# Cross-attention and FFN layer: the rectified middle layer kept in its PSUM bank

## What was changed

ScalarE's rectified middle layer is written back over its own PSUM bank and no longer to SBUF. `hid_hi` and `hid_lo` are both made from the bank, and the bank counts as free for the next result once `hid_lo` is done (`hid_lo_done`), where it was free after the rectification (`hid_out`). The three `hid` tiles are gone, and with them ScalarE's waits for their reuse. The head-dimension-first row order is in both kernels.

```diff
-        hid = [sb(f"hid{i}", [P, 2, T]) for i in range(3)]
...
-                 ("k", "A", "C", k_out, 1), ("h0", "G", "B", hid_out, 4), ("h1", "G", "C", hid_out, 4),
-                 ("h2", "G", "A", hid_out, 4), ("h3", "G", "B", hid_out, 4), ("v", "A", "C", v_done, 1),
+                 ("k", "A", "C", k_out, 1), ("h0", "G", "B", hid_lo_done, 4), ("h1", "G", "C", hid_lo_done, 4),
+                 ("h2", "G", "A", hid_lo_done, 4), ("h3", "G", "B", hid_lo_done, 4), ("v", "A", "C", v_done, 1),
...
                 def hidden(i):
                     alone(act, act_passed, hid_mm, st.count("G", 4, i + 1))
-                    if i in (0, 3):
-                        alone(act, act_passed, hid_lo_done, st.count("G", 4, 0 if i == 0 else 1))
                     for u in range(2):
                         f = 2 * i + u
-                        ins = nc.scalar.activation(hid[i % 3][:, u, :], BANK_OF[f"h{i}"][:, u, :], ACT.Relu,
+                        ins = nc.scalar.activation(BANK_OF[f"h{i}"][:, u, :], BANK_OF[f"h{i}"][:, u, :], ACT.Relu,
                                                    bias=b1_col[:, f:f + 1])
                     ins.then_inc(hid_out, 1)
 
                 def hidden_hi(i):
                     alone(act, act_passed, hid_out, st.count("G", 4, i + 1))
                     alone(act, act_passed, f_mm, st.count("G", 1, 0))
-                    nc.scalar.activation(hid_hi[:, 2 * i:2 * i + 2, :], hid[i % 3][:, :, :], ACT.Copy).then_inc(hid_hi_done, 1)
+                    nc.scalar.activation(hid_hi[:, 2 * i:2 * i + 2, :], BANK_OF[f"h{i}"][:, :, :], ACT.Copy).then_inc(hid_hi_done, 1)
...
                 def hidden_lo(i):
                     alone(dve, dve_passed, hid_hi_done, st.count("G", 4, i + 1))
-                    nc.vector.tensor_tensor(hid_lo[:, 2 * i:2 * i + 2, :], hid[i % 3][:, :, :],
+                    nc.vector.tensor_tensor(hid_lo[:, 2 * i:2 * i + 2, :], BANK_OF[f"h{i}"][:, :, :],
                                             hid_hi[:, 2 * i:2 * i + 2, :].bitcast(fp32), ALU.subtract).then_inc(hid_lo_done, 1)
```

## What the kernel has to compute

```python
# x, ctx: [64, 128, 256]; mask: [64, 1, 1, 128]
v, k = ctx @ Wv + bv, ctx @ Wk + bk            # each to 16 heads of 16
q = layernorm(x) @ Wq + bq
energy = einsum('nqhd,nkhd->nhqk', q, k)
energy = where(mask == 0, -1e20, energy)
attn = softmax(energy / sqrt(16), axis=3)
x = x + einsum('nhqk,nkhd->nqhd', attn, v).reshape(...) @ Wo + bo
h = relu(layernorm(x) @ W1 + b1)               # [64, 128, 1024]
out = x + h @ W2 + b2
```

## Where the time went without the edit

| | before |
|---|---|
| time, median of 3 runs | 893.86 us (892.99 to 898.9) |
| profiled execution: its own time | 900.64 us |
| its span in the trace | 898.8 us |
| PE (TensorE matmul) busy | 817.1 us, 91% |
| DVE (VectorE) busy | 781.8 us, 87% |
| POOL (GpSimd) busy | 503.6 us, 56% |
| ACT (ScalarE) busy | 461.5 us, 51% |
| chain that ended last, by engine | PE 70%, DVE 14%, issue 6%, ACT 3% |

### Its profile

The page is one execution under the profiler, slowest core; times in us unless marked ns, Lnnn a source line. Parts: engine busy times, 40 slices in busy tenths (PEclk is TensorE's granted clock), DMA queues, the critical chain, the costliest instruction groups (busy, mean ns, idle before and its releaser), DMA issues.

```text
span 898.8 us, 27292 instructions
## 1 busy us (share of the span) xinstructions
PE 817.1 (91%) x9024; PEld 766.9 (85%) x9024; DVE 781.8 (87%) x1358; ACT 461.5 (51%) x839; POOL 503.6 (56%) x490
## 2 busy tenths in 40 slices
PE   4577999999999999999999999999999999999886
PEld 3467998889888888988888899888889988889886
DVE  6856999999999999999999999999999999998663
ACT  4233555565545556554555555456555544655442
POOL 5444576655556666555666655566565556655230
PEclk9677999999999999999999999999999999999999
DMA  7443444443334444334444433344443334434110
GB/s 244 132 132 97 139 137 127 138 145 110 116 123 135 125 136 145 111 117 120 135 125 136 147 113 115 118 135 125 136 148 114 115 117 134 125 107 121 48 49 24
DMA packets 106494, 110.41 MB, mean 123 GB/s; under 512 B 13664, under 2 KB 93408, under 8 KB 106208
## 3 DMA queue, kind: packets, MB, share of 16 engines
q1 hardware_dynamic: 103200, 109.23, 40.6%
q10 hardware_dynamic: 3264, 0.79, 0.4%
HBM read 32.91 MB, written 8.39 MB: 46 GB/s over the span
## 4 chain that ended last, share of the span: by engine, by line
PE 70%; DVE 14%; issue 6%; ACT 3%; DMA 1%; POOL 1%; DVEq 1%; ACTq 0%; POOLq 0%; SPq 0%
PE bank_A L693 23%; PE bank_B L693 16%; PE scores L707 12%; PE bank_C L693 10%; DVE hid_lo L570 6%; PE attn_ps L744 5%; DVE minus_max L550 4%; PE bank_C L754 2%; PE bank_A L754 1%; ACT hid L434 1%; DVE max_parts L555 1%; ACT hid_hi L441 1%; DMA q_rows<-max_rows 1%; PE attn_ps L725 1%; DMA denom<-attn_raw 1%
## 5 line engine op out<-in xcount | busy, mean ns | idle before, releaser
L419 ACT ACTIVATE probs<-scores 128x1024 f32<-128x1024 f32 x128 | 127.2, 1021 | 122.6 <-PE scores L707 122.6
L550 DVE TENSOR_REDUCE minus_max<-scores 128x8 f32<-128x1024 f32 x128 | 150.4, 1215 | 17.0 <-PE scores L707 16.2
L693 PE MATMUL bank_A<-w_hi,hid_lo 128*128 128x256 f32 x512 | 150.5, 294 | 8.8 <-DVE hid_lo L570 8.7
L570 DVE TENSOR_TENSOR hid_lo<-hid,hid_hi 128x512 fp32r<-128x512 f32 x128 | 143.4, 1155 | 9.2 <-ACT hid_hi L441 9.1
L693 PE MATMUL bank_A<-w_lo,hid_hi 128*128 128x256 f32 x512 | 143.0, 279 | 0.0
L693 PE MATMUL bank_A<-w_hi,hid_hi 128*128 128x256 f32 x512 | 142.9, 279 | 0.0
L337 POOL TENSOR_TENSOR q_rest<-q_rest,q_parts 128x512 f32<-128x512 f32 x32 | 37.4, 1170 | 185.1 <-ACT q_parts L460 185.1
L608 DVE RECIPROCAL denom<-denom 128x256 f32<-128x256 f32 x64 | 111.0, 1737 | 3.7 <-DMA denom<-attn_raw 3.7
L693 PEld LDWEIGHTS bank_A<-w_hi,hid_lo 128*128 128x128 f32 x512 | 96.1, 188 | 14.5 <-ACT hid L434 10.9
L693 PEld LDWEIGHTS bank_A<-w_lo,hid_hi 128*128 128x128 f32 x512 | 96.4, 188 | 0.0
L693 PEld LDWEIGHTS bank_A<-w_hi,hid_hi 128*128 128x128 f32 x512 | 96.0, 188 | 0.0
(11 more groups left out here) (115 smaller groups left out, 2550.5 us busy)
## 6 DMA issues: line engine op xcount, KB each, us to landing
q_rows<-q_parts SPq DMA_DIRECT2D x192, 128.0 KB, 2.4
k_rows<-k_parts SPq DMA_DIRECT2D x192, 128.0 KB
x_in<-in_x SPq DMA_DIRECT2D x32, 256.0 KB, 2.7
ctx_in<-in_ctx_t SPq DMA_DIRECT2D x32, 256.0 KB, 2.9
x_res<-in_x SPq DMA_DIRECT2D x32, 256.0 KB, 2.7
numer<-attn_raw SPq DMA_DIRECT2D x32, 256.0 KB, 2.4
denom<-attn_raw SPq DMA_DIRECT2D x32, 256.0 KB, 2.4
out<-x_bias SPq DMA_DIRECT2D x32, 256.0 KB, 2.2
```

Of the source, the lines that this page charges most:

```text
L419: nc.scalar.activation(probs[:, half * 8:half * 8 + 8, :], scores[half][:, :, :], ACT.Exp, scale=SCORE_SCALE).then_inc(probs_done, 1)
L550: nc.vector.tensor_reduce(minus_max[:, half * 8:half * 8 + 8], scores[half][:, :, :], axis=AX.X, op=ALU.max, negate=True).then_inc(max_don ...
L570: nc.vector.tensor_tensor(hid_lo[:, 2 * i:2 * i + 2, :], hid[i % 3][:, :, :], hid_hi[:, 2 * i:2 * i + 2, :].bitcast(fp32), ALU.subtract).t ...
L693: ins = nc.tensor.matmul(out_ap, lhs(a, k), rhs(b, k), start=first and n == 0, stop=last and n == len(runs) - 1)
```

## Measured

Run time went up by 9.6%.

The changed kernel takes 981.54 us (median of 4 runs, 978.02 to 982.47) where the kernel before takes 893.96 us: ratio 1.096, 95% interval 1.0911 to 1.1009. It is 87.6 us slower. The forecast was 923 us with a range up to 936.

What follows compares the result with a forecast made beforehand. The prediction took TensorE to pace the step, almost without gaps except behind VectorE's maxima. To the 894 us before it added 35 us for bank B's hold and took off 5 us: 923 us, range 905 to 936.

Steps and rivals of the forecast that it cites:

- The sum, 894 + 35 - 5: Whole kernel: 894 us before, plus 35 us of net TensorE hold over 30 steps, less 5 us elsewhere; forecast 923 us.
- Bank B is the one that matters, the product starts at 514.2: First product 3: bank B's hold until tile 0's hid_lo moves its start from 511.35 to 514.2, the maxima's transpose 1.6 us later.
- Net 1.15 us per step, +35 us: TensorE, 30 steps with both stages: 1.6 us later, about 0.45 us back from the second product's old wait.
- I take off 5 us: Splits and contention elsewhere: 5 us gained, as little of VectorE's saved time counts.
- The rival, that VectorE paces the step and the kernel ends near 872 us: Steady step: VectorE's 1.9 us saved outweighs 1.15 us of hold, 0.75 us over 30 steps; faster by over 1%: chance 0.08.

## Afterwards

### Why the forecast had the direction and the place right, and the size wrong

**The step that failed.** The sum, 894 + 35 - 5, had TensorE's waits only. It gave each matmul its old length, so the granted clock behind a stall stood in it at nothing, and that measured 27.6 us. It put the hold of bank B in front of first product 3 at 35 us, which measured 48.6; it had no term for the same bank's hold by tile 3 (10.5 us with the rest of the change); and it took off 5 us of which the runs show nothing. Together these are 27.6 + 13.6 + 10.5 + 5 = 57 of the 58.5 us between 923 and 981.5. The clock is the largest, but it isn't enough alone: with the clock kept up the changed kernel took 954.0 us, still above the range.

**The main cause.** The change lets a PSUM bank go only after VectorE's low-half split. The next product that needs bank B stands on TensorE ahead of the transpose of the maxima, and the split that frees the bank stands on VectorE behind the maxima. So TensorE stands still for about 2.6 us in each step, and in most of them the granted clock is down from 2.4 to 1.2 GHz for some 3 us when the work goes on. Two numbers show it. The hold alone, with one word changed in the kernel before and all data in SBUF, takes 970.8 us against 896.7 in the same comparison. The changed kernel with tile 0's split moved ahead of the maxima, and everything else kept, takes 902.1 us against 981.5.

**What the 87.6 us are made of**, by medians. To keep the clock up, first product 2 was computed twice into the same bank, which fills half of the stall:

| part | how | us |
|---|---|---|
| bank B held by tile 0, clock kept up | hold alone plus a repeated product in the stall: 943.5 - 894.9 | 48.6 |
| the rest of the change, clock kept up (a full-clock step grows by 0.45 us, by bank B held for tile 3) | changed kernel plus the repeated product: 954.0 - 943.5 | 10.5 |
| the granted clock | 981.5 - 954.0 | 27.6 |

The parts add up to 981.5 - 894.9 = 86.6 us by how they are made, so their sum proves nothing. The kernel before took 894.0, 896.7 and 894.9 us in the three comparisons that they come from, and so a part is good to about 3 us. The repeated product does not move the end of the stall, and the steady steps differ by the clock (27.9 us against 29.2); it makes the last steps of the kernel longer, by about 5 us in the traces, which counts with the first part here and comes off the third. The traces give the sum a check of their own. Over the 28 steps from the first to the 29th start of first product 3, 1.29 us for tile 0's hold is 36.1 us, 0.45 us for tile 3's hold is 12.6 us, and the changed kernel with the repeated product is 31.5 us shorter there than without it: 80.2 us in all, where the two loops differ by 79.7.

**"Bank B is the one that matters, the product starts at 514.2": right.** The last matmul of product 2 started at 511.24 us before, so the forecast gap in front of first product 3 was 514.2 - 511.24 = 2.96 us from start to start; it is 2.85 us.

**"Net 1.15 us per step, +35 us": right in mechanism, a little small.** With the hold alone and the clock full, a step is 27.45 us and not 26.16, so 1.29 us. In 30 steps that is 39 us. The spans of the two traces differ by 41.7 us (940.5 and 898.8), and the medians by 48.6: the traced execution of the kernel before took 900.64 us, one of its longest, where its executions ran from 893.0 to 900.9.

**Left out: tile 3's hold.** The forecast looked at bank B for product 3 only. The output projection fills the same bank later and had to wait for tile 3's split. That lengthens a full-clock step from 27.45 to 27.9 us. With tile 3 alone put back to SBUF the full-clock steps were 27.45 us again, and the kernel took 958.4 us. This is 23.1 us less, more than 30 x 0.45 = 13.5, since the low clock also came in fewer steps.

**Left out: the clock, 27.6 us.** The sum took each matmul at its old length. A stall of 1.0 us stood in the trace of before without a drop, and the forecast did not ask what one of 2.6 us would do. It costs about 1.3 us in a step, as much as the hold itself. That term alone would have moved the forecast from 923 to about 950 us. Long stalls aren't needed for it: with tile 0 alone back in SBUF, where only waits of about 1.0 and 0.65 us are left, steps at full clock were 26.3 us, 0.2 us longer than before, and those with the low clock 27.9 us, and there were 16 of these among 26.

**"I take off 5 us": wrong.** No run shows anything of VectorE's saving coming back. Its busy time fell by 67.5 us, while its idle time in front of tile 3's split alone grew from 3.0 to 78.9 us.

**The rival, that VectorE paces the step and the kernel ends near 872 us: false.** Even with the stall removed by reordering, and VectorE at 702.5 us busy instead of 781.8, the kernel took 902.1 us, 0.6% more than before. Faster splits were worth nothing in this schedule, with the stall or without it. They were not tried with the old release of the banks, since the bank can't be free before the split that reads it.

**PSUM traffic.** Rectifying in the bank costs little at most: with all of it in place, all holds too, and only the split moved, the kernel is 5.4 us (0.6%) slower than before. How much of that is traffic and how much tile 3's hold (0.29 us of wait in a step) was not separated.

**Open.** What decides whether a given stall is followed by the low clock is not settled. In the changed kernel a stall of 2.60 us before 147.78 was not, and one of 2.57 us before 525.44 was; with tile 3 back in SBUF, of two stalls of 2.71 us one was and one was not; with tile 0 back in SBUF, the same two short waits were followed by it in 16 of 26 steps and not in the other 10.

### What to carry to other kernels

When a buffer is to be released later, follow the whole rotation: for each next user of the buffer, compare its place in its engine's program with the place of the new releaser in the other engine's program. Here the releaser stood behind 4.3 us of unrelated work, and moving it ahead recovered nine tenths of the loss. And price a new stall on TensorE twice, once as idle time and once as the slower matmuls behind it: here 2.6 us of idling, half of it new, lengthened most steps by another 1.3 us through the low clock. Waits of 1.0 and 0.65 us did it too, in more than half of the steps.

### What was not expected of the hardware

- What made a split slow was what GpSimd was doing when it started. The 1155 ns of the trace of before are the mean of two kinds, 0.68 us and 1.78 us. Of its 128 splits, all with both inputs in SBUF, 57 started while a GpSimd operation of 128x512 with two inputs was running, and 55 of these took 1.7 us or more, and ended 0.5 to 0.6 us behind GpSimd's. The other 71 took 0.68 to 0.69 us, also where a GpSimd subtraction started during them; this one then took 1.59 us, where it takes 1.28 in the changed kernel. One slow split, in the timeline of before:

```profile
513.69 1.59 POOL L362 TENSOR_TENSOR attn_lo<-numer,attn_hi 128x512 fp32r<-128x512 f32 x1 [0.18 <-POOL attn_hi L359]
514.06 1.77 DVE L570 TENSOR_TENSOR hid_lo<-hid,hid_hi 128x512 fp32r<-128x512 f32 x1
```

  Out of PSUM a split took 0.67 to 0.69 us whatever ran beside it. With the hold alone, and all data still in SBUF, tile 3's split came at another moment of GpSimd's work and fell from 1.78 to 0.69 us by itself, and the mean from 1155 to 936 ns. The Trainium skill, "GPSIMD Engine Reference", section "1. Specifications", says that GpSimd's way into SBUF is shared with VectorE and that VectorE instructions with two SBUF inputs contend for it; the trace agrees with its 1.78 against 0.69 us.
- ScalarE read and wrote the same PSUM bank at no extra cost: rectifying 128x256 took 0.42 to 0.46 us onto its own bank and 0.45 to 0.49 us into SBUF. Its copy to `hid_hi` took 0.60 us out of the bank, and 0.63 us out of SBUF.
- The granted clock was low not only behind one long stall. With tile 0 back in SBUF, waits of 1.02 and 0.65 us, parted by one small transpose, were followed by a window at 0.57 (in 16 of 26 steps there was such a stretch), while the single wait of about 1.0 us of the kernel before (and 0.27 us some two microseconds later) left the clock full from 200 to 800 us.
- More work made the kernel faster: 384 matmuls whose results are computed a second time, placed in the stall, took 27.6 us off.
